# A decoder layer on one core: both attentions in one block, score units moved into the self attention's last steps, experts inside both branches

### What is the reference?

```python
x = _layernorm(x + _L0_attn_ref(x, Q, K, V, O), axis=-1)
x = _layernorm(x + _L0_xattn_ref(x, ctx_1024, ctx_1024, Wq, bq, Wk, bk, Wv, bv, Wo, bo, mask), axis=-1)
x = _layernorm(x + _L0_ffn_ref(x, norm_weight, gate_w, w1, b1, w2, b2), axis=-1)
# in the cross attention
scores = jnp.einsum('bhqd,bhkd->bhqk', PQ, PK)
scores = jnp.where(mask, neg, scores)
p = jax.nn.softmax(scores, axis=-1)
p = jnp.where(mask, jnp.float32(0.0), p)
```

### What was edited?

- One block holds both attentions, and the branch on the flag is taken once: each of its two programs runs from the first self batch to the end of the experts, with no join between.
- Row units of cross batch 0 become items of steps 2 to 8 of the last self batch, those of batch 1 of steps 13 to 16; the shift of batch 0 is made in step 12, and its transfer is issued there.
- Column units 0 to 3 of cross batch 0 follow steps 14 to 17, and their exponentials on ScalarE steps 15 to 18. Their PSUM and the buffer `prob` are those that the self attention has left by then.
- In step 14 VectorE makes the third batch's queries (the chain of five operations) ahead of that step's row maxima.
- The cross attention's body 0 has the products with the values, the last output projection and row units of batch 2; the last batch's norm, queries and their store and load lie in bodies 0 and 1, its row units in bodies 1 and 2. Its shift is transposed at the end of body 2, not of body 1. All five bodies are unrolled.
- The copy of the normalised z goes from VectorE to ScalarE.

```diff
+        def last_steps(plan):
+            steps = {t: list(names) for t, names in STEP_ITEMS.items() if t < 13}
+            for rb, at in ((0, (2, 3, 3, 5, 6, 7, 8, 8)), (1, (13, 13, 14, 14, 15, 15, 16, 16))):
+                each = plan.rows // 8
+                for j, t in enumerate(at):
+                    steps[t] = steps.get(t, []) + [("row", rb, i) for i in range(each * j, each * (j + 1))]
+            steps[12] = [("shift", 0)] + steps[12]
+            return steps
...
+                pl = Place(B - 1, False, True, plan)
                 for t in range(H + 4):
+                    step(pl, plan, t)
+                    if t == AHEAD_STEP:
+                        pe.wait_ge(masked, B * H + 4)
+                    if t == AHEAD_STEP + 1:
+                        pe.wait_ge(prob_T_copied, B * H - 4 + 2)
+                    if t >= AHEAD_STEP and t - AHEAD_STEP < AHEAD:
+                        columns_ahead(plan, t - AHEAD_STEP)
...
-                    if t == (13 if pl.last else 15) and not pl.first:
+                    if t == (14 if pl.last else 15) and not pl.first:
...
+        def rows_at(plan, b, u):
+            if plan.n == 1:
+                units = {(0, 1): (2, 0, 2), (0, 3): (2, 2, 4), (1, 0): (2, 4, 5), (1, 1): (2, 5, 8),
+                         (1, 3): (3, 0, 1), (2, 0): (3, 1, 4), (2, 1): (3, 4, 8)}.get((b, u), (0, 0, 0))
...
+        def shift_at(plan, b, u):
+            return {(0, 0): 1, (1, 2): 2, (2 if plan.n == 1 else 1, 3 if plan.n == 1 else plan.units - 1): 3}.get((b, u))
...
         @block.sync
         def _(sp):
-            for b in range(ROW_LEAD):
-                shift(b)
-            sp.wait_ge(qparts3_ready, 1)
-            q_round(sp, g, B - 1, 16, q3_stored, q3_loaded)
...
+            first_part.sync(sp)
+            def program(plan):
+                first_part.sync_program(sp)(plan)
+                load_shift(sp, g, 1)
+                sp.wait_ge(qparts3_ready, 1)
+                q_round(sp, g, B - 1, 16, q3_stored, q3_loaded)
+                load_shift(sp, g, 2)
...
+                load_shift(sp, g, 3)
...
@@ tensor, body of the cross attention
+                        if b == 0:
+                            pv_unit(0, u)
                             if u == 0:
+                                turn_shift(nc, pe, g, 1, ps[0])
+                                last_out()
+                            if u and u % n == 0:
+                                turn_z(0, u // n - 1)
...
+                            if u + AHEAD < units:
+                                col_unit(plan, 0, u + AHEAD)
+                            rows(b, u)
+                            continue
+                        if (b, u) == (1, 1) and n == 1:
+                            last_queries()
...
-                out_proj(nc, psx[0], z_Ts, o_T, 0).then_inc(o_made, 1)
-                turn_shift(0, psx[1])
-                out_proj(nc, psx[0], z_Ts, o_T, 1).then_inc(o_made, 1)
-                pe.wait_ge(shift_copied, 1)
-                turn_shift(1, psx[1], S // 2)
-                pe.wait_ge(ops_loaded, ALL_OPS)
-                bodies(pe, body)
+                first_part.tensor_program(pe, lambda plan, u: col_unit(plan, 0, u))(plan)
+                for b in range(B + 1):
+                    body(b)
+                moe.tensor(pe, turn_tokens)
             for_either(pe, early_open, program)
-            moe.tensor(pe, turn_tokens)
```

More of the change, by code:

```diff
@@ L364, in made @@
             def made(self, name):
-                return self.at(name) + 1 if self.first else self.b * NI + (NI_FIRST - NI) + self.at(name) + 1
+                n = sum(isinstance(m, str) for m in self.names[:self.at(name) + 1])
+                return n if self.first else self.b * NI + (NI_FIRST - NI) + n
             def base(self, eng):
@@ L371, in emptied_at @@
             def emptied_at(self, n):
-                names = self.names()
-                eng = by(names[n])
-                return eng, self.base(eng) + sum(by(m) == eng for m in names[:n + 1])
+                name = self.names[n]
+                if name[0] == "row":
+                    return row_max, name[1] * self.rows + name[2] + 1 + 2
+                if name[0] == "shift":
+                    return shift_copied, name[1] + 1
+                eng = by(name)
+                return (proj_act if eng == "act" else proj_dve), self.base(eng) + sum(
+                    isinstance(m, str) and by(m) == eng for m in self.names[:n + 1])
             def emptied(self, name):
@@ L388, in wait_bank, with turn_bank @@
                 pe.wait_ge(proj_dve, pl.base("dve"))
-        ROW_STEP = 13
         def slot(h):
             return h % 4 or 4 * (h // 4 % 2)
[L396 to L405, removed]
+        def turn_bank(h, last):
+            return psT if last and h > 12 else (psT, psS[0], psS[1], psT)[(h + 3) % 4]
         psS = [ps2[0][:, 0:512], ps2[0][:, 512:1024], ps2[1][:, 0:512], ps2[1][:, 512:1024]]
@@ L499, in body, with scalar @@
                         ch.done()
[L501 to L507, removed]
+                    if h == 9 and pl.last:
+                        shift_parts(nc, pool, g, plan, 0)
+            def program(plan):
+                body(Place(0, True, False), plan)
+                with pool.Fori(0, B - 2) as i:
+                    body(Place(i + 1, False, False), plan)
+                body(Place(B - 1, False, True, plan), plan)
+                shift_parts(nc, pool, g, plan, 1)
+            return program
+        def scalar(act):
             half = lambda w, n: w[n * H // 2:(n + 1) * H // 2].rearrange("(j two) h m -> (two h) j m", two=2)
@@ L564, in step @@
                 for name in pl.items(t):
-                    if by(name) != "act":
+                    if name[0] == "shift":
+                        copy_shift(nc, act, g, name[1], pl.bank(name))
+                    if not isinstance(name, str) or by(name) != "act":
                         continue
@@ L624, in _, with y_proj, tensor_program @@
             pe.sem_inc(prob_T_ready, 4)
[L626 to L631, removed]
+            y_proj(pe, 0, 0, ps[0])
+            y_proj(pe, 0, 1, ps[1])
+            pe.wait_ge(proj_dve, 1)
+            y_proj(pe, 0, 2, ps[0])
+            pe.wait_ge(proj_dve, 2)
+            y_proj(pe, 0, 3, ps[1])
+        def y_proj(pe, b, j, bank):
+            for i in range(2):
+                last = nc.tensor.matmul(bank[:, i * S:(i + 1) * S], qk_T[:, 8 * i + j, :], x_T[:, bass.ds(b * S, S)],
+                                        start=True, stop=True)
+            last.then_inc(proj_ready, 1)
+        def tensor_program(pe, columns_ahead):
             def v_proj(n, bank):
@@ L764, in step @@
                 if t - 3 < H and (t >= 3 or not pl.first):
-                    turn(pl.b, t - 3)
+                    turn(pl.b, t - 3, pl.last)
                 for name in pl.items(t):
                     item(pl, plan, name)
[L768 to L775, removed]
                 if t % 4 == 3 and (t >= 7 or not pl.first):
                     pv_four(pl, t - 7)
[L779 to L784, removed]
             def program(plan):
@@ L955, in body @@
                     for name in pl.items(t):
-                        if by(name) == "dve":
+                        if name[0] == "row":
+                            row_max_unit(nc, dve, g, plan, name[1], name[2], pl.bank(name))
+                        elif name[0] != "shift" and by(name) == "dve":
                             item(pl, plan, name, ch, chl, chq)
@@ L1343, in cross_and_moe_block, with due, rows_through, row_bank @@
         psm = ps[1][:, 0:S]
-        def bodies(eng, body):
-            body(0, True, True, False)
-            body(1, False, True, False)
-            with eng.Fori(2, B) as b:
-                body(b, False, False, False)
-            body(B, False, False, True)
-        def due(step, n, first, last):
-            gr = step // n - 1
-            return gr if step % n == 0 and (gr >= 0 or not first) and (gr < 0 or not last) else None
+        psC = [ps2[1], ps2[0]]
+        psO = ps2[1][:, 0:S]
+        psN = ps2[0][:, 0:S]
+        psQ = ps2[0][:, 512:1024]
+        def due(step, n, b):
+            gr = step // n - 1
+            return gr if step % n == 0 and (gr >= 0 or b > 1) and (gr < 0 or b < B) else None
+        def rows_at(plan, b, u):
+            if plan.n == 1:
+                units = {(0, 1): (2, 0, 2), (0, 3): (2, 2, 4), (1, 0): (2, 4, 5), (1, 1): (2, 5, 8),
+                         (1, 3): (3, 0, 1), (2, 0): (3, 1, 4), (2, 1): (3, 4, 8)}.get((b, u), (0, 0, 0))
+            else:
+                lead = (2, 4)[b] if b < 2 else plan.units
+                units = (b + ROW_LEAD, min(3 * max(u - lead, 0), plan.rows), min(3 * max(u - lead + 1, 0), plan.rows))
+            return [(units[0], i) for i in range(units[1], units[2])]
+        def shift_at(plan, b, u):
```

(172 more changed lines are left out.)

406 lines of the change are left out of this document (195 added, 211 removed).

### What did one profiled run look like?

The page is one execution under the profiler, slowest core; times in us unless marked ns, Lnnn a source line. Parts: engine busy times, 40 slices in busy tenths (PEclk is TensorE's granted clock), DMA queues, the critical chain, the costliest instruction groups (busy, mean ns, idle before and its releaser), DMA issues. The chain is left out here.

```text
span 316.2 us, 7099 instructions
## 1 busy us (share of the span) xinstructions
PE 274.4 (87%) x2200; PEld 206.5 (65%) x2200; DVE 174.1 (55%) x731; ACT 162.7 (51%) x456; POOL 89.7 (28%) x198
## 2 busy tenths in 40 slices
PE   0888899999999999999869479899895999999990
PEld 0865677686867868686767466566563376776690
DVE  0577546476785569476685047564665162333346
ACT  1337776777677676867622023346554643333420
POOL 0013534446343453436330120113233100000003
PEclk9999999999999999999979697999999899999997
DMA  8900100001012100301030001920000000000002
GB/s 222 319 9 11 38 15 0 10 20 35 2 60 50 33 17 0 100 19 34 3 93 10 7 6 39 270 64 6 1 0 7 1 1 2 0 0 2 0 0 66
DMA packets 23373, 12.43 MB, mean 39 GB/s; under 512 B 7362, under 2 KB 23077, under 8 KB 23333
## 3 DMA queue, kind: packets, MB, share of 16 engines
q1 hardware_dynamic: 22082, 11.38, 13.5%
q10 hardware_dynamic: 1254, 0.60, 0.7%
HBM read 10.18 MB, written 1.70 MB: 38 GB/s over the span
## 5 line engine op out<-in xcount | busy, mean ns | idle before, releaser
L488 POOL TENSOR_TENSOR prob<-prob,rinv 128x128 f32<-128x128 f32 x64 | 25.9, 404 | 99.7 <-DVE rinv L850 99.4
L490 POOL TENSOR_TENSOR prob<-prob,rinv 128x256 f32<-128x256 f32 x64 | 39.4, 616 | 0.0
L843 DVE CUSTOM_DVE_ANT_0 prob<-pd,causal 128x128 f32<-128x128 f32 x64 | 18.3, 285 | 33.5 <-PE pd L723 16.3
L629 PE MATMUL ps<-x_T,big 128*128 (+1 forms) x128 | 31.3, 386 | 2.3 <-ACT ctx_T L569 1.2
L541 ACT ACTIVATE prob<-prob,nmax 128x256 f32<-128x256 f32 x64 | 31.9, 498 | 0.0
L548 ACT ACTIVATE prob_T<-px 128x384 f32<-128x384 f32 x32 | 15.7, 490 | 28.3 <-PE px L735 28.2
L539 ACT ACTIVATE prob<-prob,nmax 128x128 f32<-128x128 f32 x64 | 25.3, 395 | 6.2 <-DVE nmax L845 6.2
L1112 PEld LDWEIGHTS pd<-k_op 128*128 128x128 f32 x224 | 26.3, 192 | 3.4 <-issue 2.9
L1217 DVE SCALAR_TENSOR_TENSOR k_op<-pd,comb,k_op 128x128 f32<-128x128 f32 x48 | 13.5, 344 | 26.9 <-PE pd L1112 26.9
L245 DVE TENSOR_REDUCE nmaxx<-ps 128x4 f32<-128x512 f32 x32 | 21.2, 688 | 11.1 <-PE ps L237 9.8
L1465 ACT ACTIVATE probx<-pd 128x1024 f32<-128x1024 f32 x16 | 16.4, 1025 | 20.6 <-PE pd L1563 20.6
(11 more groups left out here) (219 smaller groups left out, 607.4 us busy)
## 6 DMA issues: line engine op xcount, KB each, us to landing
q_op<-q_parts_d SPq DMA_DIRECT2D x12, 192.0 KB
big<-in_L_ffn_w SPq DMA_DIRECT2D x4, 512.0 KB, 7.6
k_op<-k_parts_d SPq DMA_DIRECT2D x36, 32.0 KB
q_parts_d<-q_parts SPq DMA_DIRECT2D x4, 192.0 KB, 1.9
y_T<-in_L_attn_Q SPq DMA_DIRECT2D x2, 256.0 KB, 4.1
z_T<-in_L_attn_K ACTq DMA_DIRECT2D x2, 256.0 KB, 4.8
x_n<-in_x SPq DMA_DIRECT2D x2, 256.0 KB, 6.2
big<-in_L_attn_V SPq DMA_DIRECT2D x1, 512.0 KB, 7.2
```

The source lines that it names most:

```text
L488: nc.gpsimd.tensor_tensor(prob[:, s, 0:P], prob[:, s, 0:P], rinv[:, s, 0:1].broadcast_to((P, P)), ALU.mult)
L490: nc.gpsimd.tensor_tensor(prob[:, s, P:3 * P], prob[:, s, P:3 * P], rinv[:, s, 1:2].broadcast_to((P, S)), ALU.mult).then_inc(prob_ready, 1)
L629: last = nc.tensor.matmul(bank[:, i * S:(i + 1) * S], qk_T[:, 8 * i + j, :], x_T[:, bass.ds(b * S, S)], start=True, stop=True)
```

### How long did it take before?

| | |
|---|---|
| time, median of 3 (lowest, highest) | 318.03 us (315.88, 320.89) |
| profiled execution, its own time | 317.95 us |
| its span | 316.2 us |
| busy: TensorE, weight load | 274.4 us (87%), 206.5 us (65%) |
| busy: VectorE, ScalarE, GpSimd | 174.1 us (55%), 162.7 us (51%), 89.7 us (28%) |
| mean granted TensorE clock | 0.968 |

### Faster or slower?

Change in run time: +1.6%.

The changed kernel takes 323.39 us (median of 4, 320.77 to 325.90) against 318.12 us: 1.0164 times the time before, 95% interval 1.0109 to 1.0219. Timed once more, beside other variants, it took 321.31 us, 1.0113 times (1.0012 to 1.0215). The ratios leave out executions that lay over 1.5% above the fastest of their kernel. By the two ratios the changed kernel is slower by 5.2 and 3.6 us (their intervals together allow 0.4 to 7.0 us); 306.5 us had been forecast. The execution profiled here took 324.35 us, with a span of 322.6 us and a mean TensorE clock of 0.958.

What follows compares the result with a forecast made beforehand. TensorE was taken to bound the self attention, but not the passage to the cross attention, where VectorE's row maxima pace the drain. Gains of 20.5 us less costs of about 5, 2 and 2 us left 11.5 us: 306.5 us, range 299 to 314.

Steps and rivals of the forecast that it cites:

- The border's idle time goes, 4 us, and the projection runs at full clock, 2.5 us: Between self and cross attention: TensorE's unexplained idle gap disappears, 4 us, and the output projection at full clock saves 2.5 us.
- The drain of the self attention becomes 6 us shorter, having fewer row scores: End of the self attention, paced by VectorE's row maxima: fewer row scores there shorten it by about 6 us.
- The first cross batch, prepared early, saves 6 us: Start of the cross attention: first batch's scores, exponentials and shift loads, done early, save about 6 us.
- The branch before the experts gives back 2 us: Before the experts: the branch, an idle time of 2.95 us, gives back 2 us.
- Eight row units in a nearly full TensorE cost 5 us: Last self batch: eight row units inserted into steps where TensorE is nearly full cost about 5 us.
- Two waits, for the reloaded queries and for the shift, cost 2 us each: Last cross batch: row maxima await stored and reloaded queries, about 2 us; the shift's copy and transfer stand open, about 2 us.
- the sum of the gains: Border gap, projection, drain, first cross batch and branch before the experts: together 20.5 us saved.
- The way to the other side: Inserted row units stretch the last self batch by 12 us, new waits cost 4 us each: about 319 us; slower by over 2% 0.05.
- the loss is clock alone: Rival in the follow-ups: schedule neutral, granted clock causes the loss; a rerun would lie at 1.000 to 1.008; no chance given.

### Why was the prediction wrong?

The forecast was 306.5 us, a gain of 20.5 us less costs of 9 us; the kernel became 3.6 to 5.2 us slower than 318 us. The main cause: the gain at the border between the two attentions is 9.3 us where 20.5 us was forecast, and three costs use it up. With these costs taken off the kernel took 306.95 us, 0.9708 of the time before, which is the 9.3 us (7.4 to 11.2 us by the interval). That kernel leaves the eight row units of the first cross batch out, reads the last batch's row scores from the queries of the batch before, and transposes the last shift one unit earlier. With the row units put back it took 314.09 us, 0.9879 of before: they cost 5.4 us. With the two waits of TensorE for transfers put back as well it was 1.0113 of before: they cost 7.4 us.

These are steps of one chain of ratios, so that 9.3 less 12.8 gives the slowdown by construction. The traces bear out the two costs on their own, 5.3 us and 7.2 to 7.3 us. But from the copy of z ahead of the inserted row units to the experts' first product the two traces of the changed kernel take 0.1 us more and 1.3 us less than the one of the kernel before. So it is shown why nothing was gained; that the kernel is slower, and not just level, lies in no stretch that the traces single out, and this remainder stays open.

- *The border's idle time goes, 4 us, and the projection runs at full clock, 2.5 us.* Right in kind: from the end of the self attention to the end of the projection it took 10.9 us before (173.67 to 184.56) and 5.7 us after (179.19 to 184.86), 5.2 us less. The Trainium skill ("TensorE: Matmul & The Clock Gate", What's actually happening) says that a halved clock is the default and that activity releases it. The trace before agrees: behind 4.22 us of idle time the first 16 products took 3.78 us, while all 32 take 3.84 us in the new schedule, where TensorE had been idle for only 1.11 us and had taken up other products before them.
- *The drain of the self attention becomes 6 us shorter, having fewer row scores.* This term was too large: 22.19 us became 20.16 us, both at a mean clock of 0.92, and 18.6 us in a second trace at 1.00. In the drain TensorE still stops for VectorE, which makes the third batch's queries ahead of row maxima as it did before (the first line is of the kernel before, the second of the changed one):

```profile
161.23 0.23 PE L236 MATMUL ps<-maskb,identb 128*128 128x128 bf16 x1 [2.49 <-DVE nmaxx L245]
...
168.62 0.23 PE L289 MATMUL ps<-maskb,identb 128*128 128x128 bf16 x1 [1.57 <-DVE nmaxx L299]
```

- *The first cross batch, prepared early, saves 6 us.* Also too large. From the projection's end to body 3's first column unit it took 39.1 us before (184.56 to 223.63); without the two waits it takes 36.0 us (184.65 to 220.68), 3.1 us less, and the clock accounts for part of that (a mean of 0.96 before, 1.00 without the waits). Bodies 1 and 2 now hold 12 of the row units where they held 8, and the query products of the last batch with them. That the sum counted what left the first body and not all that arrived behind it is the likely reason; no run tests it.
- *The branch before the experts gives back 2 us.* About right, but by luck, not through the idle time that was named. That fell from 2.74 to 1.01 us on TensorE's products (2.95 to 1.21 us on its weight loads), and then TensorE waits 1.72 us for the last batch's normalised tokens, a wait that it did not have before. From the last output product to the transpose of those tokens it is 7.5 us (243.17 to 250.64) instead of 9.0 us (239.10 to 248.11), a gain of 1.5 us. It comes from the clock: the four products of 128x512 in between took 3.68 us before, at 0.69 from 245 to 250 us, and take 1.98 us now.
- *Eight row units in a nearly full TensorE cost 5 us.* Right: 26.96 us of the last batch became 32.24 us, and with them left out it was 26.97 us.
- *Two waits, for the reloaded queries and for the shift, cost 2 us each.* The places were right and the price was about half of what was measured. In idle time alone they are 1.4 and 2.2 us. But behind the waits the granted clock fell (0.50 from 205 to 210 us, 0.71 from 225 to 230 us in one trace, 1.00 in the same windows without the waits). Taking them away gave 7.4 us. From the end of the self attention to the experts (us, then busy us and instructions of TensorE, its weight load, VectorE, ScalarE and GpSimd, then the TensorE clock, DMA share and GB/s), before, after, and without the two waits:

```profile
173.67:243.65 69.98, 56.46 (x525) 39.80 (x526) 35.51 (x128) 28.94 (x52) 16.89 (x44) 0.93 0.16 45
...
179.19:245.98 66.79, 52.82 (x490) 35.94 (x491) 33.36 (x123) 26.25 (x51) 12.88 (x31) 0.92 0.16 46
...
178.97:238.60 59.63, 48.29 (x490) 33.57 (x491) 33.31 (x123) 26.08 (x51) 13.13 (x31) 1.00 0.19 51
```

Of the 7.2 us between the last two lines, 4.5 us is TensorE's busy time for the same 490 products (52.8 and 48.3 us), done at a higher clock, and 2.6 us is idle time. And the mean clock of the changed kernel, 0.92, is no better than the 0.93 of before: the low clock of the border has gone, and as much has come behind the two waits.

The step that failed is therefore above all the sum of the gains: 20.5 us was forecast, and 9.3 us is what the times show. By the traces the drain gave 2.0 us instead of 6, the first cross batch 3.1 us instead of 6, the border 5.2 us instead of 6.5 and the branch 1.5 us instead of 2, together 11.8 us. Then comes the price of the two waits, 7.4 us instead of 4 us. The way to the other side that the forecast named, a self batch stretched by 12 us and waits of 4 us each, had the waits right and the stretch wrong (5.3 us). That its end of about 319 us lies near the measured 321 to 323 us is luck: with the forecast's own gain its terms give 317.5 us, and a stretch that was too large stood in for a gain that was too large.

That the loss is clock alone is not borne out: executions of the two kernels with the same mean granted clock, timed together, are 1.4 to 3.0 us apart (319.54 and 317.65 us at 0.973, for one), and the removal of each wait alone brought the time to that of before (0.9992 and 0.9981). The clock has a part in it all the same: in the first trace of the changed kernel it also fell at 33 to 36 us and in the experts (from 250 to 255 us, behind the new wait of 1.72 us, and from 265 to 275 us), in code that the change leaves alone; in the second, with the same wait, it did not. Why the fall at 33 to 36 us comes in some traces of the changed kernel and its variants stays open; the kernel before has one trace, without it.

### What carries over to other kernels?

When work is moved ahead of a border, follow the longest dependent chain behind it, not the work. Here the last batch's queries left for memory 18.5 us after the end of the self attention, 1.9 us sooner than before (197.65 less 179.19, 194.02 less 173.67). TensorE was ready for their row scores 24.2 us after it, 4.3 us sooner than it had taken them up before (203.35 less 179.19, 202.12 less 173.67), and so it waited. Between the transposes of the last shift and the column unit that reads it there were 9.9 us before (213.73 to 223.63) and 3.4 us now (223.09 to 226.50). Price a move at both ends: work taken out of a drain lands in steps that are full (5.3 us for eight row units), and two waits of 3.6 us together cost 7.2 us here, because the clock was low behind them.

Place a transfer at least one unit of work ahead of its reader where the order allows it. Transposing the shift one unit earlier, with its small operations on GpSimd moved ahead of the first batch's mean-square root, took the kernel from 1.0113 to 0.9981 of the time before, 4.2 us (an estimated 3.5 us either way), with no work removed.

### What did the hardware show that was not expected?

- A small transfer keeps its reader waiting. The load of the last shift, 24 KB, was issued at 223.82 us, and the column unit began at 226.50 us, 2.7 us later. The Trainium skill ("DMA: Bandwidth & Descriptors", Anatomy of one DMA) gives about 2.0 us as a transfer's fixed cost, measured on another path than the one used here; the trace is of that order.
- The low clock does not follow from the length of the last wait alone. In body 0 TensorE waits 1.45 us for `z_n`. In the first trace of the changed kernel the clock was 1.00 from 185 to 195 us all the same; in the trace without the query wait it was 0.77 from 185 to 190 us and 0.89 from 190 to 195 us, with the same 1.45 us. The first line is of the changed kernel, the second of the one without the query wait:

```profile
189.92 0.41 PE L1675 MATMUL px<-ident,z_aug 128*128 128x128 f32 x2 [1.45 <-DVE z_n L1857]
...
187.50 0.50 PE L1677 MATMUL px<-ident,z_aug 128*128 128x128 f32 x2 [1.45 <-DVE z_n L1857]
```

- The executions of the unchanged kernel spread from 316.06 to 320.68 us, as wide as the change's effect, at mean clocks from 0.983 to 0.963. With such a spread single executions say little, unless they have the same mean clock.
